# A graph network's node stages: GpSimd packs the summed operands, ScalarE takes over row copies, masking and a normalisation

**Profile.** The page is one execution under the profiler, slowest core; times in us unless marked ns, Lnnn a source line. Parts: engine busy times, 40 slices in busy tenths (PEclk is TensorE's granted clock), DMA queues, the critical chain, the costliest instruction groups (busy, mean ns, idle before and its releaser), DMA issues. The chain is left out here.

```text
span 10234.3 us, 229913 instructions
## 1 busy us (share of the span) xinstructions
PE 7437.2 (73%) x60850; PEld 6236.5 (61%) x60851; DVE 6435.3 (63%) x20909; ACT 3255.0 (32%) x9379; POOL 4365.8 (43%) x5493
## 2 busy tenths in 40 slices
PE   5854004778977887788887797776897775896777
PEld 5744003665546666666667676665786665786665
DVE  8998004883226666666667676555776556786557
ACT  3533001223332222222223451001660003667782
POOL 0001773000005666666663355654455552455561
PEclk8965557889986666666667898888998886998887
DMA  0000002441013333333333586557675553676553
GB/s 20 2 2 27 10 10 75 138 137 56 32 35 82 88 87 86 87 86 87 87 87 113 206 289 200 166 163 152 260 278 178 163 164 125 260 283 181 164 165 103
DMA packets 645071, 1262.17 MB, mean 123 GB/s; under 512 B 126527, under 2 KB 183434, under 8 KB 644570
## 3 DMA queue, kind: packets, MB, share of 16 engines
q1 hardware_dynamic: 424337, 704.50, 20.6%
q0 software_dynamic: 199040, 544.46, 19.6%
q10 hardware_dynamic: 21452, 10.20, 0.3%
HBM read 780.96 MB, written 477.75 MB: 123 GB/s over the span
## 5 line engine op out<-in xcount | busy, mean ns | idle before, releaser
L1177 POOL DMA_INDIRECT GS<-t1d,KI x1564 | 1481.1, 947 | 2313.1 <-POOLq L141 1393.0
L1069 PE MATMUL PS<-w,GS 128*128 128x128 f32 x6128 | 898.4, 312 | 323.2 <-DVE w L971 258.3
L1069 PE MATMUL PS<-w,AREA 128*128 128x128 f32 x6048 | 865.8, 307 | 333.2 <-DVE w L971 289.2
L1069 PEld LDWEIGHTS PS<-w,GS 128*128 128x128 f32 x6128 | 845.1, 221 | 377.5 <-DVE w L971 301.2
L1069 PEld LDWEIGHTS PS<-w,AREA 128*128 128x128 f32 x6048 | 813.3, 216 | 384.6 <-DVE w L971 332.4
L2442 DVE TENSOR_SCALAR AREA<-PS,IP 128x512 bf16<-128x512 f32 x1116 | 837.4, 751 | 217.5 <-PE PS L2452 113.6
L2464 PE MATMUL PS<-AREA 128*128 128x128 bf16 x13392 | 934.2, 220 | 54.6 <-POOL AREA L2422 54.6
L2464 PEld LDWEIGHTS PS<-AREA 128*128 128x128 bf16 x13392 | 843.1, 98 | 194.3 <-issue 64.3
L971 DVE TENSOR_TENSOR w<-PS,KI 128x512 f32<-128x512 f32 x964 | 666.6, 691 | 318.0 <-issue 306.1
L2422 POOL TENSOR_TENSOR AREA<-AREA,w 128x192 int32<-128x192 int32 x1116 | 547.8, 504 | 613.1 <-PE PS L2464 320.5
L2404 ACT ACTIVATE GS<-PS 128x512 f32<-128x512 f32 x1116 | 666.4, 597 | 391.3 <-PE PS L2464 391.0
(11 more groups left out here) (420 smaller groups left out, 14913.1 us busy)
## 6 DMA issues: line engine op xcount, KB each, us to landing
xbuf<-GS SPq DMA_DIRECT2D x1116, 256.0 KB
XR<-in_edge_attr SPq DMA_DIRECT2D x780, 256.0 KB
pbuf<-AREA SPq DMA_DIRECT2D x482, 256.0 KB
GS<-t1d,KI POOLq DMA_INDIRECT x1564
AREA<-t2d ACTq DMA_DIRECT2D x121, 64.0 KB
GS<-xbuf,KI POOLq DMA_INDIRECT x484
keyd<-AREA POOLq DMA_INDIRECT x482
AREA<-xbuf,KI POOLq DMA_INDIRECT x480
```

Of the source, the lines that this page charges most:

```text
L1069: i = e.matmul(PS[:, s % 3, 0:128], feats(s)[0:m, r, 0:D], SELW[s % 3][0:m, width * r:width * r + 128], start=(r == 0), stop=(r == 3))
L1177: e.indirect_dma_start(GS[0:m, s, r, 0:wide], None, table, bass.IndirectOffsetOnAxis(ap=idx[0:m, c:c + 1].bitcast(U32), axis=0)).then_inc( ...
```

**Starting point.**

| | layer 1 nodes | layer 2 nodes | layer 3 nodes |
|---|---|---|---|
| line of `evac` followed | L2231 | L2736 | L2786 |
| its first and last start, us | 5498.8, 5691.0 | 8516.9, 8647.3 | 10049.8, 10217.0 |
| stationary loads from `AREA`, mean ns | 316 and 324 | 323 | 322 |
| stationary loads from `XR`, mean ns | 216 and 213 | none | 302 |
| VectorE copy of turned rows (L2118), mean ns | 676 | none | 677 |
| VectorE's wait for ScalarE's `evac`, us in all | 18.5 | 21.1 | 14.9 |

**Reference program.**

```python
def L1(x, ...):                       # node part
    h_out = jnp.where(deg[:, None] > 0, agg + h @ loop_w, h)
    return jax.nn.relu(h_out)         # agg = sum of alpha * (h[src] + rh); h = x @ w.T
def L2(x, ...):
    return ALPHA * (agg_fwd @ W_src.T + b_src) + (1.0 - ALPHA) * (agg_bwd @ W_dst.T + b_dst)
def L3(node, ...):
    agg = ssum / jnp.maximum(cnt, 1.0)[:, None]
    out = node + agg @ W_rel.T + b_rel + node @ W_root.T
    ln = (out - mu) * jax.lax.rsqrt(var + EPS) * gamma + beta
    return jax.nn.relu(ln)
...
h = jnp.maximum(_layernorm(x, axis=-1), 0.0)
x = x + L1(h, ...)
h = jnp.maximum(_layernorm(x, axis=-1), 0.0)
x = x + L2(h, ...)
h = jnp.maximum(_layernorm(x, axis=-1), 0.0)
x = x + L3(h, ...)
```

**Patch.** GpSimd copies the group's sums from the strided view to dense buffers `DNS`, two groups ahead, and the matrix products read those. ScalarE copies the turned rows to `HTT`. In layer 1 ScalarE applies the mask while it moves the product out of PSUM, and VectorE's four masked operations become one addition. In layer 2 the bias is added to the loaded residual rows by GpSimd. In layer 3 ScalarE applies the norm's scale and shift in place, and VectorE keeps gamma, beta and the last operation.

```diff
--- before.py
+++ after.py
@@ -1276,11 +1276,11 @@
             e.scalar_tensor_tensor(out=self.nm[s][0:n, :], in0=self.mv[s][0:n, :, 0], scalar=-1.0,
                                    in1=self.rs[s][0:n, :], op0=ALU.mult, op1=ALU.mult).then_inc(self.e_, 1)
 
-        def apply(self, e, out, xt, g):
+        def apply(self, e, out, xt, g, func=ACT.Relu):
             n, s = grows[g], g % 2
             e.wait_ge(self.e_, 2 * g + 2)
             for j in range(4):
-                i = e.activation(out[0:n, j, 0:D], xt[0:n, j, :], ACT.Relu, bias=self.nm[s][0:n, j:j + 1],
+                i = e.activation(out[0:n, j, 0:D], xt[0:n, j, :], func, bias=self.nm[s][0:n, j:j + 1],
                                  scale=self.rs[s][0:n, j:j + 1])
             i.then_inc(self.f, 1)
 
@@ -2008,12 +2008,16 @@
                 e.tensor_copy(t[:], PS[:, 7, 0:128]).then_inc(wc, 1)
         return raw, done, rw, rep, wc, n
 
-    def nodes(p, xin, hin, xout, turned, mm, evac, combine, finish, souts, ready, norm="act", side=None):
-
+
+    DNS = [[KI[:, 2432 + 512 * (2 * a + i):2944 + 512 * (2 * a + i)] for i in range(2)] for a in range(2)]
+    assert 4480 <= max(NR * 12, 4480) and 5 * NPC <= 2432
+
+    def nodes(p, xin, hin, xout, turned, mm, evac, combine, finish, souts, ready, norm="act", side=None, dense=1, plus=None):
 
 
         xl, gl = [p.sem(f"xl{i}") for i in range(3)], [p.sem(f"gl{i}") for i in range(3)]
         tp_, tc, pmm, ev, cb, fi = (p.sem(k) for k in ("tp", "tc", "pmm", "ev", "cb", "fi"))
+        dn_, xb = p.sem("dns"), p.sem("xb")
         nr = Norm(p, "q")
         st = [[p.sem(f"st{a}_{i}") for i in range(3)] for a in range(len(souts) + 1)]
         outs = ([(xout, XT3, cb)] if xout is not None else []) + souts
@@ -2043,8 +2047,32 @@
 
         @p.on("gpsimd")
         def _(e):
+            def operands(g):
+
+                if g >= NG:
+                    return
+                n = grows[g]
+                if g >= 2:
+                    e.wait_ge(pmm, g - 1)
+                for a in range(dense):
+                    i = e.tensor_copy(DNS[a][g % 2][:, 0:4 * n].rearrange("f (j p) -> f j p", j=4), jp(AB[:, a, :], g))
+                i.then_inc(dn_, 1)
+
+            def add(g):
+                if plus is None or g >= NG:
+                    return
+                n = grows[g]
+                e.wait_ge(xl[g % 3], 16 * (g // 3 + 1))
+                e.tensor_tensor(XT3[g % 3][0:n], XT3[g % 3][0:n], plus[0:n].unsqueeze(1).to_broadcast([n, 4, D]), ALU.add
+                                ).then_inc(xb, 1)
+            operands(0)
+            operands(1)
+            e.wait_ge(*ready)
+            add(0)
             for g in range(NG):
                 n = grows[g]
+                operands(g + 2)
+                add(g + 1)
                 if side:
                     side[0](e, g, n, nr, lambda ring: stored(e, ring, g))
                 for a, (d, ring, sem) in enumerate(outs):
@@ -2080,15 +2108,27 @@
                     turn(g + 1)
                 if turned:
                     e.wait_ge(tc, g + 1)
+                e.wait_ge(dn_, g + 1)
                 if g >= 2:
                     e.wait_ge(cb, g - 1)
                 mm(e, g, grows[g]).then_inc(pmm, 1)
 
         @p.on("scalar")
         def _(e):
+            def rows(g):
+
+                n = grows[g]
+                if turned:
+                    if g >= 2:
+                        e.wait_ge(pmm, g - 1)
+                    e.wait_ge(tp_, g + 1)
+                    e.activation(HTT[g % 2][:, 0:4 * n], PS[:, 3, 0:4 * n], ACT.Copy).then_inc(tc, 1)
+            rows(0)
             for g in range(NG):
                 if g:
                     nr.root(e, g - 1)
+                if g + 1 < NG:
+                    rows(g + 1)
                 e.wait_ge(pmm, g + 1)
                 if g:
                     e.wait_ge(cb, g)
@@ -2100,7 +2140,11 @@
                             e.wait_ge(side[1], g - 2)
                     stored(e, HO, g - 1)
                     nr.apply(e, HO[(g - 1) % 2], XT3[(g - 1) % 3], g - 1)
+                elif g:
+                    nr.apply(e, SC[(g - 1) % 2], SC[(g - 1) % 2], g - 1, ACT.Identity)
             nr.root(e, NG - 1)
+            if norm != "act":
+                nr.apply(e, SC[(NG - 1) % 2], SC[(NG - 1) % 2], NG - 1, ACT.Identity)
             if norm == "act":
                 if NG >= 3:
                     e.wait_ge(fi, NG - 2)
@@ -2111,19 +2155,8 @@
 
         @p.on("vector")
         def _(e):
-            def copyt(g):
-                e.wait_ge(tp_, g + 1)
-                if g >= 2:
-                    e.wait_ge(pmm, g - 1)
-                e.tensor_copy(HTT[g % 2][:, 0:4 * grows[g]], PS[:, 3, 0:4 * grows[g]]).then_inc(tc, 1)
-            if turned:
-                copyt(0)
-
             def fin(g):
-                if norm == "act":
-                    e.wait_ge(nr.f, g + 1)
-                else:
-                    e.wait_ge(nr.e_, 2 * g + 2)
+                e.wait_ge(nr.f, g + 1)
                 for ring in (TO, HO):
                     if norm != "act" or ring is TO:
                         stored(e, ring, g)
@@ -2131,10 +2164,10 @@
             for g in range(NG):
                 if g:
                     nr.scale(e, g - 1)
-                if turned and g + 1 < NG:
-                    copyt(g + 1)
                 e.wait_ge(ev, g + 1)
                 e.wait_ge(xl[g % 3], 16 * (g // 3 + 1))
+                if plus is not None:
+                    e.wait_ge(xb, g + 1)
                 if hin is not None:
                     e.wait_ge(gl[g % 3], 16 * (g // 3 + 1))
                 if norm != "act" and g >= 3:
@@ -2214,19 +2247,21 @@
             e.memset(TZ[:], 0.0).then_inc(mkd, 1)
 
         def mm(e, g, n):
-            ag, ae = jp(AB[:, 0, :], g), jp(AB[:, 1, :], g)
+            ag, ae = DNS[0][g % 2], DNS[1][g % 2]
             for j in range(4):
                 c = slice(128 * j, 128 * j + 128)
-                e.matmul(PS[0:n, bk(0, g), c], ag[:, j, :], WT_[:], start=True, stop=False)
-                e.matmul(PS[0:n, bk(0, g), c], ae[:, j, :], WRT[:], start=False, stop=True)
+                e.matmul(PS[0:n, bk(0, g), c], ag[:, n * j:n * j + n], WT_[:], start=True, stop=False)
+                e.matmul(PS[0:n, bk(0, g), c], ae[:, n * j:n * j + n], WRT[:], start=False, stop=True)
                 h = HTT[g % 2][:, n * j:n * j + n]
                 e.matmul(PS[0:n, bk(1, g), c], h, WL[:], start=True, stop=True)
                 i = e.matmul(PS[0:n, bk(2, g), c], h, WT_[:], start=True, stop=True)
             return i
 
         def evac(e, g, n):
-            e.activation(P2S[0:n], bank(1, n, g), ACT.Copy)
+
             e.wait_ge(mkd, 1)
+            for j in range(4):
+                e.activation(P2S[0:n, j, :], bank(1, n, g)[:, j, :], ACT.Copy, scale=MK[0:n, 4 * g + j:4 * g + j + 1])
             for j in range(4):
                 i = e.activation(T3[0:n, j, :], bank(2, n, g)[:, j, :], ACT.Copy, scale=NM[0:n, 4 * g + j:4 * g + j + 1])
             return i
@@ -2238,10 +2273,7 @@
                                            in1=P2S[0:n, j, :], op0=ALU.mult, op1=ALU.add)
             i.then_inc(cc, 1)
             e.wait_ge(cc, 2 * g + 1)
-            for j in range(4):
-                i = e.scalar_tensor_tensor(out=Q[0:n, j, :], in0=Q[0:n, j, :], scalar=MK[0:n, 4 * g + j:4 * g + j + 1],
-                                           in1=T3[0:n, j, :], op0=ALU.mult, op1=ALU.add)
-            i.then_inc(cc, 1)
+            e.tensor_tensor(Q[0:n], Q[0:n], T3[0:n], ALU.add).then_inc(cc, 1)
             e.wait_ge(cc, 2 * g + 2)
             return e.scalar_tensor_tensor(out=XT3[g % 3][0:n], in0=Q[0:n], scalar=0.0, in1=XT3[g % 3][0:n],
                                           op0=ALU.max, op1=ALU.add)
@@ -2260,7 +2292,7 @@
             e.tensor_tensor(T3O[g % 2][0:n], HO[g % 2][0:n],
                             ROUT[0:n, 4 * g:4 * g + 4].unsqueeze(2).to_broadcast([n, 4, D]), ALU.mult).then_inc(t3s, 1)
 
-        nodes(p, x1d, t1d, x2d, True, mm, evac, combine, finish, [(t3d, T3O, t3s), (t2d, TO, None)], (wq, 1), side=(side, t3s))
+        nodes(p, x1d, t1d, x2d, True, mm, evac, combine, finish, [(t3d, T3O, t3s), (t2d, TO, None)], (wq, 1), side=(side, t3s), dense=2)
         p.run()
 
 
@@ -2727,7 +2759,7 @@
         def mm(e, g, n):
             for a in range(2):
                 for j in range(4):
-                    i = e.matmul(PS[0:n, bk(a, g), 128 * j:128 * j + 128], jp(AB[:, a, :], g)[:, j, :], mats[a][:],
+                    i = e.matmul(PS[0:n, bk(a, g), 128 * j:128 * j + 128], DNS[a][g % 2][:, n * j:n * j + n], mats[a][:],
                                  start=True, stop=True)
             return i
 
@@ -2742,14 +2774,12 @@
                                            scalar=ROUT[0:n, 4 * g + j:4 * g + j + 1],
                                            in1=P2S[0:n, j, :], op0=ALU.mult, op1=ALU.add)
             i.then_inc(cc, 1)
```

(13 more changed lines are left out.)

**Effect.** About level: a run takes 0.22% more time than it did.

The changed kernel took 10271.95 us (median of 18 runs, 10258.83 to 10289.13), against 10248.87 us for the kernel before (18 runs): a ratio of 1.0022, with a 95% interval of 1.0015 to 1.0029. The prediction was 10190 us, faster; the kernel became 23 us slower. The profiled execution took 10280.66 us, with a span of 10279.0 us.

The account below looks back on a forecast made before the run. Limits: VectorE, then TensorE, in layer 3; dependence rings in layers 2 and 1. Gains of 34, 14 and 14 us, less 6 us back, gave 56 us off: 10190 us, range 10165 to 10222.

Parts of the forecast that it names:

- the ring: Chain of dependent steps between groups: layer 2's would lose the 0.69 us bias addition; layer 1's would stay near 7.4 us.
- Layer 2 gains 14 us: Layer 2 node stage: bias addition leaves VectorE, 17 us in all, part lost to waiting and slowed operations; 14 us off.
- the overlap: Layer 2: GpSimd's two copies, one addition and two issues need 4.3 us of the new 4.7 us period.
- The saving: Layer 2: the bias addition of 0.69 us leaves the chain of dependences, 17 us in all.
- Layer 3 gains 34 us, at 5.6 us a group: Layer 3 node stage: period falls from 7.0 to 5.6 us, TensorE becomes the limit; about 34 us off.
- the 45 us: Layer 3: VectorE loses four scalings (27.9 us in all) and the copy (16.9 us), 45 us together.
- Layer 1 gains 14 us: Layer 1 node stage: VectorE loses 45 us of work, but dependent steps with ScalarE stay near 7.4 us; 14 us off.
- 6 us back in layer 1 for slowed operations: Layer 1: GpSimd's copies slow other operations, as its product does masked ones (509 ns against 343); 6 us back.
- The rival named for slower: GpSimd's strided copies cost 3.2 us each; periods 8.5 us (layer 2), 9 (layer 1), kernel about 10315 us; chance of slower 0.03.

**Why the prediction was wrong.**

The main cause of the measured outcome: in layer 2's node stage GpSimd's new burst (two copies of 1.06 us and one addition of 1.26 us a group on average) makes one of VectorE's operations on SBUF stand still. It is a TENSOR_SCALAR of 128x4 elements, and it takes 2.25 us instead of 0.17. It lies in the ring that sets the stage's pace (combine, residual, moments, root, evacuation, next combine). The hold is 50 us over 24 groups, against 17 us saved by taking the bias from VectorE, and the stage grew from 130.4 to 163.7 us. With layer 2's stage alone put back, the kernel took 10229.83 us against 10252.41 for the kernel before. It is contention and not a wait for results: the kernel before with the same GpSimd work on scratch, which no engine reads, took 214.3 us in that stage, all of the loss inside one VectorE addition; and the changed kernel with only that TENSOR_SCALAR's output sent to PSUM took 141.3 us there with the burst unchanged.

The Trainium skill, "SBUF — State Buffer", section "Who interferes with whom", states that a VectorE instruction contends with GpSimd in a two-port mode, which a tensor_scalar can enter, and with two inputs in SBUF against a GpSimd instruction that reads SBUF; that one with at most one SBUF input outside those modes does not; and that whoever issues first holds the shared ports for its whole instruction while the other is fully blocked. On which operations are held the traces agree: the bn_stats (280 ns) and layer 1's products read from PSUM (344 ns) kept their prices inside GpSimd's work, two-input operations were held (a residual addition took 4.33 us instead of 0.69), and the TENSOR_SCALAR was held with its output in SBUF (2.48 us) and not with it in PSUM (0.17 us). On who is held, and for how long, two rows go beyond it: the TENSOR_SCALAR was held through three GpSimd instructions and not one, and that residual addition is recorded as starting 0.44 us before the first copy and was held all the same.

Point by point:

- "Layer 2 gains 14 us" was wrong in sign: it lost 33. The step that failed is the overlap: it summed GpSimd's busy time (4.3 us of a new period of 4.7), took it to fit beside VectorE's, and put the slowed VectorE operations and the waiting at 3 us together, where the TENSOR_SCALAR alone lost 50. The prices were nearly right: 1.06 us for a copy and 1.26 for the addition, against 1.07 for each. The question was which VectorE operation stands beside the burst and whether it lies in the ring. The profile before held the sign of it: four masked operations at 509 ns against 343, beside one GpSimd product. That is 17 us of stall from one GpSimd operation a group; three in a row were put at a fraction of it. The saving was right: without the copies, the GpSimd addition of the bias brings layer 2 from 130.4 to 120.5 us.
- "Layer 3 gains 34 us, at 5.6 us a group" was right in kind, and more than twice too large: it gained 15.7, at 6.3. VectorE lost the 45 us as forecast. TensorE became the limit, as forecast too, but two things in its part were left out. The dense operands, which were to shorten it, did harm: without them the stage took 141.9 us and with them 151.5, and the trace has TensorE waiting 17.8 us for GpSimd's copies, a wait that is absent without them. The granted clock doesn't explain this difference: from first to last evacuation it was 0.68 with the copies and 0.71 without, but 0.74 in the kernel with layer 2 put back, which has the copies in layer 3 and took 149.4 us there. And the clock was taken for given. With eight spare products a group it was 0.92 instead of 0.66 (start and end of the stage included), the wait for the copies was 2.1 us, and the period was 5.6 us.
- "Layer 1 gains 14 us" was wrong in sign: it lost 11. VectorE's relief was real, busy time fell from 165 to 135 us. But the ring was mis-sized. Its pace was to be 7.4 us. With everything but the dense operands it was 8.3, 7 us more for the stage than before. In that trace VectorE waits 42.1 us for ScalarE's scaled copies (18.5 before), and 27.5 us (16.0 before) for the load of the residual rows, which the list of SyncE issues only after the previous `combine`; the sum left this load out. How the 7 us divide between the two was not tested. The dense operands added 4 us more, in two ways that no run separates. TensorE's products wait for the copies (17.1 us in the stage). And the clock fell from 0.89 to 0.81: behind every second group TensorE is idle for 3.3 to 4.2 us and is granted 0.50 for the products that follow, where the kernel before has gaps of 1.4 to 2.4 us. Spare products brought the clock to 0.95 and the stage from 203.2 to 196.2 us, with the wait for the copies unchanged.
- "6 us back in layer 1 for slowed operations" was not what happened: the stall beside GpSimd's product is about 17 us before (166 ns on each of 100 masked operations) and 17 us after (461 ns on the residual operation and 209 ns on the addition, 25 times each). The copies run mostly while VectorE reads PSUM there, and its products kept their 344 ns.
- The rival named for slower was strided copies at 3.2 us each. They cost 1.06, and no row had given the 3.2. The time came out slower by another way.

The Trainium skill, "TensorE: Matmul & The Clock Gate", Part 1, states that the clock goes between 1.2 and 2.4 GHz by how busy TensorE has been; the trace agrees, with 1.00 through a busy group, and 0.50 in the group behind 3.6 us of idleness.

What stays open: the stage times account for 29 us of slowdown where 23 were measured, and for 35 of the 42 us that layer 2's return brought. Outside the three stages the seven traces differ by up to 33 us (9740.5 to 9773.8), so times of the whole kernel can't confirm a stage's figure more closely.

**What to carry to other kernels.**

Before moving work to GpSimd, lay its burst beside VectorE's list and mark the operations that read two operands from SBUF or go from SBUF to SBUF as a scalar operation; if one of them lies in the ring that sets the pace, the price here was the rest of the burst, for an operation of 128x4 elements as for one of 128x512. That the burst fits into GpSimd's idle time is not enough. Where another engine needs the result, look also at what stands before the burst in GpSimd's list: copies written two groups ahead came late, behind stores that waited for VectorE. And making TensorE's part cheaper can come out dearer in a stage that TensorE does not bound, if the longer idleness brings the lower clock, as in layer 1 here (0.89 to 0.81).

**What the runs showed of the hardware.**

- The hold lasts for the burst and not for one GpSimd instruction. The TENSOR_SCALAR that began at 8604.07, in the first of the two copies, ended at 8606.55, behind both copies and the addition; VectorE did not get in between them.
- By the recorded starts, VectorE's 128x512 addition began 0.44 us before the first copy of the spare work (8607.92, 8608.36) and still ended 0.57 us after the burst. In the kernel before, the like addition beside the same store's issue alone took 0.69 us. Where its claim to SBUF was lost isn't shown by the records.
- Redirecting 128x4 results to PSUM took the instruction from 2.48 to 0.17 us, under the same burst.
- Eight unused 128x128 products a group made two stages 7 and 17 us shorter.
